# Turning the rows of a mixture-of-experts layer with transposing DMAs in place of TensorE, and standing the down projection two blocks behind

## The chip, the cores and the metric

One core of a Trainium2 chip runs the whole program. The metric is the device time of one execution in microseconds (us). The engines are TensorE (PE, with its weight load PEld), VectorE (DVE), ScalarE (ACT), GpSimd (POOL) and SyncE (SP), which computes nothing and issues DMAs. A copy is issued by SP, ACT or POOL and is carried by 16 DMA engines that all share.

## The reference

Thirty-two images of 96x96x3 go through a patch projection to 1152 tokens of width 256, one attention layer, and then the layer that the change touches:

```python
logits = xt @ gate_w.T
scores = softmax(logits); topk_w, topk_i = top_k(scores, 2)        # E = 8 experts, 2 per token
comb = zeros((T, E)).at[arange(T)[:, None], topk_i].add(topk_w)
for e in range(E):
    y = y + comb[:, e:e+1] * ((silu(xt @ w1[e]) * (xt @ w3[e])) @ w2[e])   # 256 -> 704 -> 256
y = y + (silu(x @ sw1) * (x @ sw3)) @ sw2                                   # shared expert, 384 wide
h = h + y          # xt, x: layernorm(h); everything in float32
```

## The kernel before

**Stages.** The program has one hand-written instruction stream per engine; semaphores order them. Patch projection and first layer norm fill the first 40 us, attention over 11 groups of 3 images follows to about 97 us, then output projection, second layer norm and router logits for 9 tiles of 128 tokens, then the routing arithmetic on DVE beside the shared expert (`s_up`, `s_down`, to 162 us), and last the loop over `BLOCKS` = 25 blocks of the experts.

**Blocks.** Each (token, expert) pair gets a slot; the slots of one expert are padded to whole blocks of 128. `row_of[:, b]` holds the token row of each slot of block b, `wts[:, b]` its weight, `blk[0, b]` its expert. The normalized tokens (`xh2`) are written once to the DRAM tensor `x2d`. POOL fetches the 128 rows of a block with an indirect DMA (`gather(b)`) into one of `AHEAD` = 4 buffers `xblk`, and adds the block's weighted result to the output rows with another (the scatter, an accumulating indirect DMA into `acc`).

**Precision.** Each float32 operand is split into a high and a low float16 half, and each product is three float16 matmuls (`passes`: high by low, high by high, low by high; the first, second and third are L835, L836 and L837). The weights of the experts are split on the chip too: 48 chunks of 352 or 384 KB, six per expert, are loaded by SP into staging buffers (`load_chunk`, L227), rounded to the high half by ACT (`chunk_hi`, L235), and the rest taken by DVE (`chunk_lo`, L241). Eight are done in attention, 20 beside the shared expert (`beside_tile`), 20 beside the first seven blocks (`beside_block`). A staging buffer is loaded again once the split of its last chunk is done.

**One block, by engine.** PE: `up(b)` (24 matmuls of 352 columns, L835 to L837, from `xT`), `bx(b + 1)` (2 float32 transposes of the next block's rows, L1023), `down(b - 1)` (18 matmuls of 256 columns, from `hidT`), `bturn(b)` (6 float32 transposes of the gated rows `hid`, L1065). ACT: `silu(b)` in two halves of 352 columns (L498), `bx_hi(b + 1)` (L479), `h_hi(b)` (L503, L505, L506). DVE: `mul(b)` in two halves (L784), `bx_lo(b + 1)` (L752), `y_ev(b - 1)` (L792), `h_lo(b)` (L797, L800, L801). POOL, whose order is what the text comes back to:

```python
            for b in range(BLOCKS):
                if b:
                    pool.wait_ge(s("acc_add"), 16 * b)
                pool.wait_ge(s("by_ev"), b + 1)
                pool.indirect_dma_start(acc, bass.IndirectOffsetOnAxis(row_of[:, b:b + 1], 0),
                                        ysb[:, b % 2, :], None, compute_op=ALU.add).then_inc(s("acc_add"), 16)
                if b + AHEAD < BLOCKS:
                    pool.wait_ge(s("bx_tr"), b + 1)
                    gather(b + AHEAD)
```

The scatter is L379, the gather L365. `by_ev` counts the blocks whose `y_ev` is done, `acc_add` the scatters that have landed (16 each), `by_mm` the blocks whose down projection is done.

Of the kernel before, what the change touches and what calls it, by code (L numbers as in the profile page):

```python
# [37 lines left out]
STAGE = 3 * D  # L38

# [6 lines left out]
LAST_MANY = 30  # L46
AHEAD = 4
# [8 lines left out]
def vit_moe(nc, x, w_proj, b_proj, pos_rows, w_att, gate_t, w1, w2, w3, sw1, sw2, sw3, out):  # L56

    ctx = ExitStack()
    with ctx:
# [6 lines left out]
        x2d = nc.dram_tensor("x2d", [TOK + P, D], F32, kind="Internal").ap()  # L66
# [5 lines left out]
        stage = sb("stage", [P, 2, STAGE])  # L72
        px = experts[:, 4 * 2 * WEXP:6 * 2 * WEXP].bitcast(F32)[:, 0:TILES * PD].rearrange("p (t d) -> p t d", t=TILES)
# [18 lines left out]
        xa = sb("xa", [P, DC * GPAD])  # L92
        x1T = xa[:, :].bitcast(F16).rearrange("p (h c t) -> p h c t", h=2, c=DC)
# [17 lines left out]
        bias_b = ob[:, 3 * D:4 * D]  # L111


        xblk = xh2[:, 0:AHEAD, :]
# [10 lines left out]
        eps = sb("eps", [P, 1])  # L125
        stats = sb("stats", [P, TILES, 6])
# [46 lines left out]
        for n in ("wproj_in0 wproj_in1 wproj_in2 w_in gate_in bias_in pos_in0 pos_in1 pos_in2 pos_in3 w_hi w_lo zero_done "  # L173
                  "pool_step ident_s consts fw_hi fw_lo h_mm h_res st ag sd rs xh x_tr x_hi x_lo "
                  "qk_mm qk_ev v_mm v_ev s_mm sq a_rdy o_mm o_raw o_turn o_r o_n oT_mm oT_s pad_z probs_z "
                  "op_mm op_res st2 ag2 sd2 rs2 xh2_s x2_tr x2_f lg_mm rt ex_s pre_mm sel_s ramp_s hot_s table_mm row_s x2_out blk_s "
                  "shared_in g_mm g_act g_mul y_mm y_add bx_tr bx_hi bx_lo bg0 bg1 ba0 ba1 bm "
                  "bh_tr bh_hi bh_lo by_mm by_ev acc_init acc_add pb_add").split():
            s(n)
# [5 lines left out]
        for i in range(STAGES):  # L185
            s(f"stage_in{i}")
# [3 lines left out]
        def expert_chunk(i):  # L190
# [12 lines left out]
            early[:, i * STAGE:(i + 1) * STAGE] for i in range(STAGES - 3)]  # L203
        assert (STAGES - 3) * STAGE <= WEXP

        def stage_of(i):
            if i < IN_ATTENTION or i >= LAST_MANY:
                return i % 3
            return (3 + i - IN_ATTENTION) % STAGES
# [50 lines left out]
        def _(sp):  # L260
# [25 lines left out]
        def _(pool):  # L286
# [14 lines left out]
            nc.gpsimd.memset(eps[:, :], LN_EPS)  # L301
            nc.gpsimd.memset(even[:, :], 0.0)
# [55 lines left out]
            pool.dma_start(x2d[TOK:TOK + P, :], xh2[:, 0, :]).then_inc(s("zero_done"), 16)  # L358
# [16 lines left out]
            for b in range(BLOCKS):  # L375
# [5 lines left out]
                if b + AHEAD < BLOCKS:  # L381
                    pool.wait_ge(s("bx_tr"), b + 1)
# [3 lines left out]
        def _(act):  # L386
# [14 lines left out]
            def std_dev(T, sfx):  # L401
                act.wait_ge(s("ag" + sfx), T + 1)
                nc.scalar.activation(std[:, T:T + 1], mv[:, T, 1:2], ACT.Sqrt, bias=eps[:, :]).then_inc(s("sd" + sfx), 1)
            act.wait_ge(s("consts"), 1)
            std_dev(0, "")
            act.dma_start(w_in, w_att).then_inc(s("w_in"), 16)
            act.dma_start(gateT[:, :, :], gate_t).then_inc(s("gate_in"), 16)
            for T in range(TILES):
# [4 lines left out]
                if T + 1 < TILES:  # L413
                    std_dev(T + 1, "")
# [37 lines left out]
            def x2_ev(T):  # L452
                act.wait_ge(s("x2_tr"), T + 1)
                nc.scalar.copy(x2T[:, T].rearrange("p c q -> p (c q)"), bank[4 + T % 2][:, 0:D]).then_inc(s("x2_f"), 1)
            std_dev(0, "2")
            o_evict(GROUPS - 1)
            for T in range(TILES + 1):
                if T:
                    x2_ev(T - 1)
                if T + 1 < TILES:  # L460
                    std_dev(T + 1, "2")
# [15 lines left out]
            def bx_hi(b):  # L477
                act.wait_ge(s("bx_tr"), b + 1)
                nc.scalar.activation(xT[:, 0].rearrange("p c q -> p (c q)"), bank[7][:, 0:D], ACT.Copy,  # L479
                                     scale=XS).then_inc(s("bx_hi"), 1)  # L480

# [8 lines left out]
            bx_hi(0)  # L490
            acc_init(TILES - 2)
            acc_init(TILES - 1)

# [7 lines left out]
            def h_hi(b):  # L501
                act.wait_ge(s("bh_tr"), b + 1)
                nc.scalar.activation(hidT[:, 0, 0:4, :].rearrange("p c q -> p (c q)"), bank[4][:, :], ACT.Copy,  # L503
                                     scale=HS).then_inc(s("bh_hi"), 1)
                nc.scalar.activation(hidT[:, 0, 4, :], bank[5][:, 0:P], ACT.Copy, scale=HS)  # L505
                nc.scalar.activation(hidT[0:HLAST, 0, 5, :], bank[5][0:HLAST, P:2 * P], ACT.Copy,  # L506
                                     scale=HS).then_inc(s("bh_hi"), 1)
            for b in range(E - 1):
                silu(b)
                bx_hi(b + 1)  # L510
                for i in beside_block(b)[:2]:
                    chunk_hi(act, i)
                h_hi(b)
                for i in beside_block(b)[2:]:
                    chunk_hi(act, i)
            with act.Fori(E - 1, BLOCKS - 1) as b:
                silu(b)
                bx_hi(b + 1)
                h_hi(b)
            silu(BLOCKS - 1)  # L520
            h_hi(BLOCKS - 1)

        @block.vector
        def _(dve):
# [225 lines left out]
            def bx_lo(b):  # L750
                dve.wait_ge(s("bx_hi"), b + 1)
                v.scalar_tensor_tensor(xT[:, 1].rearrange("p c q -> p (c q)"), bank[7][:, 0:D], XS,  # L752
                                       xT[:, 0].rearrange("p c q -> p (c q)"), ALU.mult,
                                       ALU.subtract).then_inc(s("bx_lo"), 1)

# [15 lines left out]
            for T in range(2, TILES):  # L771
                shared_tile(T)
                for i in beside_tile(T):
                    if i == beside_tile(TILES - 1)[0]:
                        bx_lo(0)
# [5 lines left out]
            def mul(b):  # L781
                for i in range(2):
                    dve.wait_ge(s(f"ba{i}"), b + 1)
                    ins = v.scalar_tensor_tensor(hid[:, i * HALF:(i + 1) * HALF], bank[2 * i + 1][:, 0:HALF],  # L784
                                                 1 / (XS * WS), gate[:, i * HALF:(i + 1) * HALF], ALU.mult, ALU.mult)
                ins.then_inc(s("bm"), 1)

            def y_ev(b, a, added):
                if added is not None:
                    dve.wait_ge(s("acc_add"), added)  # L790
                dve.wait_ge(s("by_mm"), b + 1)
                v.tensor_scalar(ysb[:, a, :], bank[6][:, 0:D], wts[:, bass.ds(b, 1)], 1 / (HS * WS),  # L792
                                ALU.mult, ALU.mult).then_inc(s("by_ev"), 1)

            def h_lo(b):
                dve.wait_ge(s("bh_hi"), 2 * b + 1)
                v.scalar_tensor_tensor(hidT[:, 1, 0:4, :].rearrange("p c q -> p (c q)"), bank[4][:, :], HS,  # L797
                                       hidT[:, 0, 0:4, :].rearrange("p c q -> p (c q)"), ALU.mult, ALU.subtract)
                dve.wait_ge(s("bh_hi"), 2 * b + 2)
                v.scalar_tensor_tensor(hidT[:, 1, 4, :], bank[5][:, 0:P], HS, hidT[:, 0, 4, :], ALU.mult, ALU.subtract)  # L800
                v.scalar_tensor_tensor(hidT[0:HLAST, 1, 5, :], bank[5][0:HLAST, P:2 * P], HS, hidT[0:HLAST, 0, 5, :],  # L801
                                       ALU.mult, ALU.subtract).then_inc(s("bh_lo"), 1)
            for b in range(E - 1):
                mul(b)
                bx_lo(b + 1)
                chunk_lo(dve, beside_block(b)[0])
                if b:
                    y_ev(b - 1, (b - 1) % 2, 16 * (b - 2) if b > 2 else None)
                chunk_lo(dve, beside_block(b)[1])
                h_lo(b)  # L810
                for i in beside_block(b)[2:]:
                    chunk_lo(dve, i)
            with dve.Fori(2, (BLOCKS - 5) // 2) as i:
                for a in (0, 1):
                    b = 2 * i + a + 3
                    mul(b)
                    bx_lo(b + 1)
                    y_ev(b - 1, a, 16 * (2 * i + a) + 16)
                    h_lo(b)
            for b in range(BLOCKS - 2, BLOCKS):  # L820
                mul(b)
                if b + 1 < BLOCKS:
                    bx_lo(b + 1)
                y_ev(b - 1, (b - 1) % 2, 16 * (b - 2))
                h_lo(b)
            y_ev(BLOCKS - 1, 0, 16 * (BLOCKS - 2))

        @block.tensor
        def _(pe):
# [190 lines left out]
            def bx(b):  # L1020
                pe.wait_ge(s(f"x_in{b % AHEAD}"), 16 * (b // AHEAD) + 16)
                for k in range(DC):
                    ins = t.transpose(bank[7][:, k * P:(k + 1) * P], xblk[:, b % AHEAD, k * P:(k + 1) * P], ident[:, :])  # L1023
                ins.then_inc(s("bx_tr"), 1)

# [7 lines left out]
            for T in range(TILES):  # L1033
# [4 lines left out]
                if T == TILES - 1:  # L1038
                    bx(0)
# [8 lines left out]
            def up(b):  # L1048
# [3 lines left out]
                pe.wait_ge(s("bx_lo"), b + 1)  # L1052
                for i in range(2):
                    for j, base in enumerate((W1, W3)):
                        for k in range(DC):
                            o = base + k * HID + i * HALF
                            ins = passes(bank[2 * i + j][:, 0:HALF], lambda h: xT[:, h, k, :],
# [3 lines left out]
            def bturn(b):  # L1061
# [68 lines left out]
```

## Time and profile before

| | us |
|---|---|
| median of 3 runs | 352.34 (349.14 to 352.42) |
| the profiled execution: its own time | 348.07 |
| its span, first to last instruction | 346.3 |
| PE busy | 310.1 (90%) |
| DVE busy | 206.8 (60%) |
| ACT busy | 145.3 (42%) |
| POOL busy | 87.3 (25%) |
| mean granted clock of TensorE | 0.974 |

The profiled execution has a time of its own, 1.8 us above its span. All durations below are of that execution, so sums are made against 346.3 and 348.07 and not against the median, which lies 4.3 us (1.2%) higher. Busy PE time is from modelled ends of pipelined matmuls; start-to-start distances are the better measure.

### The profile page before, as it was taken

What the parts mean: (1) busy time and instruction counts of PE and PEld (TensorE: products, weight loads), DVE (VectorE), ACT (ScalarE), POOL (GpSimd) and SP (SyncE); (2) the same over time, 40 slices, a digit from 0 to 9 for tenths busy, and PEclk for the clock granted to TensorE, in tenths of its full rate; (3) what the DMA queues carried; (4) which work ended last, traced back from release to release, by engine and by line L of the source; (5) the groups of instructions that cost most, each with busy time, mean ns of one, the idle gap of its engine ahead of it and who ended that gap; (6) DMA issues with size and microseconds to landing.
All of it is one profiled execution on the core that took longest, in us unless ns stands there. A gap on an engine that the chain in (4) does not pass through costs nothing.

```text
span 346.3 us, 7718 instructions
## 1 busy us (share of the span) xinstructions
PE 310.1 (90%) x2700; PEld 244.0 (70%) x2700; DVE 206.8 (60%) x500; ACT 145.3 (42%) x338; POOL 87.3 (25%) x144
## 2 busy tenths in 40 slices
PE   0989979999787989997789998999999999999970
PEld 0678768878576989996567775777777777777750
DVE  0278669988777595688867886444444444444430
ACT  0113289898523400568465664323233332332320
POOL 4860000000013002100014345224423432442221
PEclk9999999999999696999999999999999999999997
DMA  6980003350075100599167974222221231232121
GB/s 212 404 314 2 1 2 92 89 180 2 2 230 193 57 2 15 172 283 299 39 209 185 250 207 84 45 43 32 42 52 30 34 58 34 32 47 46 17 29 17
DMA packets 21600, 35.34 MB, mean 102 GB/s; under 512 B 2624, under 2 KB 14272, under 8 KB 21440
## 3 DMA queue, kind: packets, MB, share of 16 engines
q1 hardware_dynamic: 14080, 23.73, 21.6%
q0 software_dynamic: 5328, 8.00, 12.7%
q10 hardware_dynamic: 2160, 3.15, 2.6%
q8 instruction: 24, 0.39, 0.5%
q14 instruction: 8, 0.07, 0.1%
HBM read 28.98 MB, written 5.90 MB: 101 GB/s over the span
## 4 chain that ended last, share of the span: by engine, by line
PE 72%; DVE 11%; ACT 7%; DMA 5%; issue 2%; POOLq 1%; ACTq 0%; SPq 0%; DVEq 0%
PE bank L835 14%; PE bank L836 13%; PE bank L837 13%; PE bank L997 6%; PE bank L847 6%; PE bank L1065 5%; PE bank L1017 3%; PE bank L908 3%; PE bank L893 3%; ACT experts L235 2%; DVE experts L241 2%; PE bank L917 2%; DMA experts<-in_w_proj 2%; PE bank L1029 2%; ACT experts L430 1%
## 5 line engine op out<-in xcount | busy, mean ns | idle before, releaser
L835 PE MATMUL bank<-experts,fw 128*128 x350 | 103.7, 296 | 6.2 <-DVE fw L752 2.9
L836 PE MATMUL bank<-experts,fw 128*128 x350 | 103.4, 295 | 0.0
L837 PE MATMUL bank<-experts,fw 128*128 x350 | 103.4, 295 | 0.0
L379 POOL DMA_INDIRECT out<-fw,row_of x25 | 40.5, 1621 | 132.5 <-DVE fw L792 121.7
L835 PEld LDWEIGHTS bank<-experts,fw 128*128 128x128 f16 x350 | 34.0, 97 | 23.1 <-issue 12.9
L784 DVE SCALAR_TENSOR_TENSOR fw<-bank,fw 128x352 f32<-128x352 f32 x50 | 26.0, 522 | 38.7 <-ACT fw L498 38.7
L498 ACT ACTIVATE fw<-bank 128x352 f32<-128x352 f32 x50 | 23.0, 462 | 50.8 <-PE bank L837 47.2
L837 PEld LDWEIGHTS bank<-experts,fw 128*128 128x128 f16 x350 | 34.1, 97 | 11.9
L836 PEld LDWEIGHTS bank<-experts,fw 128*128 128x128 f16 x350 | 34.1, 97 | 10.9
L847 PE MATMUL bank<-experts 128*128 128x256 f32 x108 | 27.8, 414 | 8.0 <-DMA experts<-in_w_proj 8.0
L503 ACT ACTIVATE fw<-bank 128x512 f16<-128x512 f32 x25 | 14.9, 596 | 43.8 <-PE bank L1065 43.8
L365 POOL DMA_INDIRECT xh<-x2d,row_of x25 | 25.0, 1000 | 30.0 <-DVE row_of L730 22.7
L847 PEld LDWEIGHTS bank<-experts 128*128 128x128 f32 x108 | 21.8, 209 | 11.6 <-issue 8.0
L997 PEld LDWEIGHTS bank<-xa,shared_w 128*128 128x128 f32 x216 | 28.3, 210 | 0.5
L997 PE MATMUL bank<-xa,shared_w 128*128 128x128 f32 x216 | 28.5, 294 | 0.0
L362 POOL DMA_DIRECT2D x2d<-xh x9 | 4.9, 540 | 85.0 <-DVE xh L549 85.0
L797 DVE SCALAR_TENSOR_TENSOR fw<-bank,fw 128x512 f16<-128x512 f32 x25 | 17.2, 690 | 14.7 <-ACT fw L503 14.6
L590 DVE SCALAR_TENSOR_TENSOR experts<-experts,amask 108x432 f32<-108x432 f32 x44 | 24.4, 601 | 2.5 <-ACT experts L430 2.4
L241 DVE SCALAR_TENSOR_TENSOR experts<-stage,experts 128x704 f16<-128x704 f32 (+1 forms) x23 | 20.7, 904 | 7.5 <-ACT experts L235 6.8
L792 DVE TENSOR_SCALAR fw<-bank,wts 128x256 f32<-128x256 f32 x25 | 12.1, 482 | 22.0 <-PE bank L837 19.4
L430 ACT ACTIVATE experts<-bank,one 108x432 f32<-108x432 f32 x44 | 23.6, 624 | 1.6 <-PE bank L893 1.5
L1065 PE MATMUL bank<-ident,fw 128*128 128x128 f32 x150 | 21.8, 282 | 1.9 <-DVE fw L784 1.9
(158 smaller groups left out, 500.3 us busy)
## 6 DMA issues: line engine op xcount, KB each, us to landing
stage<-in_L_ffn_w SPq DMA_DIRECT2D x17, 352.0 KB, 4.0
experts<-in_L_ffn_w SPq DMA_DIRECT2D x10, 352.0 KB, 4.8
experts<-in_patches SPq DMA_DIRECT2D x9, 384.0 KB, 9.4
stage<-in_L_ffn_w SPq DMA_DIRECT2D x5, 384.0 KB, 3.5
xh<-in_L_ffn_w SPq DMA_DIRECT2D x5, 352.0 KB, 3.7
x2d<-xh POOLq DMA_DIRECT2D x10, 128.0 KB, 3.3
xh<-in_L_ffn_w SPq DMA_DIRECT2D x5, 256.0 KB, 3.3
shared_w<-in_L_ffn_sw SPq DMA_DIRECT2D x3, 384.0 KB, 4.9
```

The source lines that it names most:

```text
L241: nc.vector.scalar_tensor_tensor(expert_at(i // 6, 1, off, size), staged(i)[:, 0:size], WS, expert_at(i // 6, 0, off, size), ALU.mult, ALU ...
L365: pool.indirect_dma_start(xblk[:, b % AHEAD, :], None, x2d, bass.IndirectOffsetOnAxis(row_of[:, b:b + 1], 0)).then_inc(s(f"x_in{b % AHEAD} ...
L379: pool.indirect_dma_start(acc, bass.IndirectOffsetOnAxis(row_of[:, b:b + 1], 0), ysb[:, b % 2, :], None, compute_op=ALU.add).then_inc(s("a ...
L430: nc.scalar.activation(probs[0:GT, a, 4 * r:4 * r + 4, :], bank[2 + r][0:GT, 0:4 * GT].rearrange("p (h q) -> p h q", h=4), ACT.Square, bia ...
L590: v.scalar_tensor_tensor(pr, pr, 1.0, amask[0:GT, :].unsqueeze(1).to_broadcast([GT, 4, GT]), ALU.add, ALU.mult).then_inc(s("a_rdy"), 1)
L784: ins = v.scalar_tensor_tensor(hid[:, i * HALF:(i + 1) * HALF], bank[2 * i + 1][:, 0:HALF], 1 / (XS * WS), gate[:, i * HALF:(i + 1) * HALF ...
L835: t.matmul(psum, stat(0), lo, start=first, stop=False)
L836: t.matmul(psum, stat(0), hi, start=False, stop=False)
L837: return t.matmul(psum, stat(1), hi, start=False, stop=last)
L847: ins = t.matmul(bank[4 + T % 2][:, 0:D], px[:, T, k * P:(k + 1) * P], wproj_in[:, k * D:(k + 1) * D], start=k == 0, stop=k == PDC - 1)
L997: ins = t.matmul(bank[2 * (T % 2) + i][:, m * P:(m + 1) * P], shared_w[:, o:o + P], x2T[:, T, k, :], start=k == 0, stop=k == DC - 1)
L1065: ins = t.transpose(bank[4 + k // 4][0:m, (k % 4) * P:(k % 4 + 1) * P], hid[:, k * P:k * P + m], ident[:, :])
```

## The change

**The rows of x.** The second layer norm now gives rows that are already scaled by 256 (`eps_x`, a scale in the square root). ACT rounds each token tile to float16 once (`x2_high`), POOL subtracts (`x2_lo`), and `x2d` holds [high | low] as 512 float16 values per token, as many bytes as before. The gather therefore brings split rows. SP turns them with one transposing DMA per block (`turn_x`, 128x512 float16 into 4 squares of 128x128, two buffers). `bx`, `bx_hi` and `bx_lo` are gone.

**The gated rows.** `h_hi` and `h_lo` work on `hid` as it lies (704 columns, from SBUF and not from a transposed copy in PSUM) and write one row of 1408 float16 values: 704 high, the last 64 low, the first 640 low. SP turns it with one transposing DMA (`turn_hid`, 128x1408 into 11 squares). `bturn` is gone. The last high square then holds the 64 last high and the 64 last low columns, so `down` has 17 matmuls and not 18.

**The order.** PE runs `up(b)`, then `down(b - 2)`. `y_ev` stands two blocks behind as well. POOL's loop keeps its order; its wait on `bx_tr` becomes one on the turned rows (`x_t0`, `x_t1`).

**Weights.** From chunk 30 on six staging buffers are used (three of them in `shared_w` once the shared expert is done) instead of three, and from chunk 32 on SP issues the loads between the transposing DMAs.

```diff
+HL = 2 * HID
+LATE_STAGES = (1, 2, 8, 9, 10, 0)
...
@@ sync
                 if i == IN_ATTENTION + STAGES - 1:
                     sp.wait_ge(s("x2_out"), 16 * TILES)
                     sp.wait_ge(s("x2_f"), TILES)
+                if i == LAST_MANY + 2:
+                    break
                 load_chunk(sp, i)
+
+            def turn_x(b):
+                if b >= 2:
+                    sp.wait_ge(s("bg1"), b - 1)
+                sp.wait_ge(s(f"x_in{b % AHEAD}"), 16 * (b // AHEAD) + 16)
+                sp.dma_start_transpose(xT[:, b % 2], xblk[:, b % AHEAD, :]).then_inc(s(f"x_t{b % 2}"), 16)
+
+            def turn_hid(b):
+                sp.wait_ge(s("bh_lo"), b + 1)
+                if b >= 3:
+                    sp.wait_ge(s("by_mm"), b - 2)
+                sp.dma_start_transpose(hlT[:, b % 3], hl[:, b % 2, :]).then_inc(s(f"h_t{b % 3}"), 16)
+            turn_x(0)
+            turn_x(1)
+            sp.wait_ge(s("y_mm"), TILES)
+            for i in range(LAST_MANY + 2, LAST_MANY + 4):
+                load_chunk(sp, i)
+            for b in range(BLOCKS):
+                if b + 2 < BLOCKS:
+                    turn_x(b + 2)
+                turn_hid(b)
+                for i in range(LAST_MANY + 4 + 3 * b, min(CHUNKS, LAST_MANY + 7 + 3 * b)):
+                    load_chunk(sp, i)
@@ gpsimd
             for T in range(TILES):
-                pool.wait_ge(s("xh2_s"), T + 1)
-                pool.dma_start(x2d[tokens(T), :], xh2[:, T, :]).then_inc(s("x2_out"), 16)
+                pool.wait_ge(s("x2_hi"), T + 1)
+                nc.gpsimd.tensor_tensor(xhl[:, T, 1], xh2[:, T, :], xhl[:, T, 0], ALU.subtract).then_inc(s("x2_lo"), 1)
+                pool.wait_ge(s("x2_lo"), T + 1)
+                pool.dma_start(x2d[tokens(T), :], xhl[:, T].rearrange("p h d -> p (h d)")).then_inc(s("x2_out"), 16)
...
                 if b + AHEAD < BLOCKS:
-                    pool.wait_ge(s("bx_tr"), b + 1)
+                    pool.wait_ge(s(f"x_t{b % 2}"), 16 * (b // 2) + 16)
                     gather(b + AHEAD)
@@ scalar
+            def x2_high(T):
+                act.wait_ge(s("xh2_s"), T + 1)
+                nc.scalar.activation(xhl[:, T, 0], xh2[:, T, :], ACT.Copy).then_inc(s("x2_hi"), 1)
...
             def h_hi(b):
-                act.wait_ge(s("bh_tr"), b + 1)
...
+                if b >= 2:
+                    act.wait_ge(s(f"h_t{(b - 2) % 3}"), 16 * ((b - 2) // 3) + 16)
+                act.wait_ge(s("bm1"), b + 1)
+                nc.scalar.activation(hl[:, b % 2, 0:HID], hid, ACT.Copy, scale=HS).then_inc(s("bh_hi"), 1)
+
+            for b in range(BLOCKS):
+                silu(b)
+                h_hi(b)
+                if b < E - 1:
+                    for i in beside_block(b)[1:]:
+                        chunk_hi(act, i)
+                if b + 1 < E - 1:
+                    chunk_hi(act, beside_block(b + 1)[0])
@@ vector
+            def y_ev(b):
+                if b >= 2:
+                    dve.wait_ge(s("acc_add"), 16 * (b - 1))
                 dve.wait_ge(s("by_mm"), b + 1)
+                v.tensor_scalar(ysb[:, b % 2, :], bank[6 + b % 2][:, 0:D], wts[:, b:b + 1], 1 / (HS * WS),
                                 ALU.mult, ALU.mult).then_inc(s("by_ev"), 1)
             def h_lo(b):
+                dve.wait_ge(s("bh_hi"), b + 1)
+                v.scalar_tensor_tensor(hl[:, b % 2, HID:HID + HLAST], hid[:, HFULL:HID], HS, hl[:, b % 2, HFULL:HID],
+                                       ALU.mult, ALU.subtract)
+                v.scalar_tensor_tensor(hl[:, b % 2, HID + HLAST:HL], hid[:, 0:HFULL], HS, hl[:, b % 2, 0:HFULL],
                                        ALU.mult, ALU.subtract).then_inc(s("bh_lo"), 1)
+            for b in range(BLOCKS):
                 mul(b)
+                if b < E - 1:
+                    chunk_lo(dve, beside_block(b)[0])
                 h_lo(b)
+                if b >= 2:
+                    y_ev(b - 2)
+                if b < E - 1:
+                    for i in beside_block(b)[1:]:
+                        chunk_lo(dve, i)
+            y_ev(BLOCKS - 2)
+            y_ev(BLOCKS - 1)
@@ tensor
             def up(b):
...
-                pe.wait_ge(s("bx_lo"), b + 1)
+                pe.wait_ge(s(f"x_t{b % 2}"), 16 * (b // 2) + 16)
                 for i in range(2):
+                    if b:
+                        pe.wait_ge(s(f"bm{i}"), b)
...
             def down(b):
                 e = expert_of(b)
-                pe.wait_ge(s("bh_lo"), b + 1)
+                if b >= 2:
+                    pe.wait_ge(s("by_ev"), b - 1)
+                pe.wait_ge(s(f"h_t{b % 3}"), 16 * (b // 3) + 16)
...
-            for b in range(BLOCKS):
-                up(b)
-                if b + 1 < BLOCKS:
-                    bx(b + 1)
-                if b:
-                    down(b - 1)
-                else:
-                    pe.wait_ge(s("y_add"), TILES)
-                bturn(b)
-            down(BLOCKS - 1)
+            for b in range(BLOCKS + 2):
+                if b < BLOCKS:
+                    up(b)
+                if b == 2:
+                    pe.wait_ge(s("y_add"), TILES)
+                if b >= 2:
+                    down(b - 2)
```

## Rows read from the trace of the kernel before

**Rows 1.** The page: busy time; the chain that ended last, by engine.

```profile
PE 310.1 (90%) x2700; PEld 244.0 (70%) x2700; DVE 206.8 (60%) x500; ACT 145.3 (42%) x338; POOL 87.3 (25%) x144
...
PE 72%; DVE 11%; ACT 7%; DMA 5%; issue 2%; POOLq 1%; ACTq 0%; SPq 0%; DVEq 0%
```

**Rows 2.** Stretches of PE: length, PE busy (instructions), granted clock, DMA share, GB/s.

```profile
109.00:113.00 4.00, 2.27 (x18) 1.00 0.19 69
113.00:120.00 7.00, 6.89 (x34) 0.52 0.23 70
...
162.50:165.20 2.70, 0.00 (x0) 1.00 0.74 254
218.00:326.00 108.00, 108.00 (x814) 1.00 0.25 39
338.00:341.50 3.50, 0.13 (x2) 1.00 0.00 0
342.00:346.00 4.00, 0.00 (x0) 0.50 0.18 25
```

**Rows 3.** Timeline of PE in one block: start, duration, line, shape [idle before].

```profile
280.66 0.31 PE L835 MATMUL bank<-experts,fw 128*128 x1
...
284.24 0.38 PE L1023 MATMUL bank<-ident,xh 128*128 128x128 f32 x2
...
284.46 0.27 PE L835 MATMUL bank<-experts,fw 128*128 x1
...
286.62 0.87 PE L1065 MATMUL bank<-ident,fw 128*128 128x128 f32 x6
...
287.33 0.31 PE L835 MATMUL bank<-experts,fw 128*128 x1
```

**Rows 4.** Timeline of ACT, DVE and POOL in the same block.

```profile
284.44 0.47 ACT L498 ACTIVATE fw<-bank 128x352 f32<-128x352 f32 x1 [1.33 <-PE bank L837]
...
284.94 0.53 DVE L784 SCALAR_TENSOR_TENSOR fw<-bank,fw 128x352 f32<-128x352 f32 x1 [1.27 <-ACT fw L498]
...
286.85 0.48 DVE L792 TENSOR_SCALAR fw<-bank,wts 128x256 f32<-128x256 f32 x1 [1.05 <-PE bank L837]
...
288.13 1.58 POOL L379 DMA_INDIRECT out<-fw,row_of  x1 [3.75 <-DVE fw L792]
...
290.02 0.99 POOL L365 DMA_INDIRECT xh<-x2d,row_of  x1 [0.30 <-issue]
```

**Rows 5.** Instructions of single lines: duration in ns, min/median/max.

```profile
L235 ACT ACTIVATE experts<-experts x15: 777/779/847, 140.2 to 169.7; 128x704 f16<-128x704 f32 x10, 128x768 f16<-128x768 f32 x5
...
L241 DVE SCALAR_TENSOR_TENSOR experts<-experts x15: 881/887/960, 141.0 to 170.6; 128x704 f16<-128x704 f32 x10, 128x768 f16<-128x768 f32 x5
```

**Rows 6.** Issue to landing, min/median/max: gather L365, scatter L379, `acc_init` L475, loads L227.

```profile
DMA to landing us min/median/max: 2.6/2.8/5.3
...
DMA to landing us min/median/max: 3.7/3.8/6.7
...
DMA to landing us min/median/max: 1.8/4.3/5.9
...
DMA to landing us min/median/max: 2.5/4.1/15.2
```

**Rows 7.** Groups by line: busy us, mean ns.

```profile
L800 DVE SCALAR_TENSOR_TENSOR fw<-bank,fw 128x128 f16<-128x128 f32 x25 | 7.0, 281 | 0.0
```

**Rows 8.** PE: the start of the block loop and stalls inside it.

```profile
165.30 0.32 PE L835 MATMUL bank<-experts,fw 128*128 x1 [2.88 <-DVE fw L752]
...
213.88 0.32 PE L835 MATMUL bank<-experts,fw 128*128 x1 [1.35 <-DVE experts L241]
```

**Rows 9.** DVE before the loop: the splits of chunks 22, 23 and 24.

```profile
160.90 0.96 DVE L241 SCALAR_TENSOR_TENSOR experts<-stage,experts 128x768 f16<-128x768 f32 x1 [0.18 <-ACT experts L235]
161.78 0.95 DVE L241 SCALAR_TENSOR_TENSOR experts<-xh,experts 128x768 f16<-128x768 f32 x1
162.64 0.89 DVE L241 SCALAR_TENSOR_TENSOR experts<-experts 128x704 f16<-128x704 f32 x1
```

**Rows 10.** The end: the last down projection and what follows it.

```profile
335.88 0.28 PE L835 MATMUL bank<-experts,fw 128*128 x1 [1.90 <-DVE fw L801]
...
338.24 0.48 DVE L792 TENSOR_SCALAR fw<-bank,wts 128x256 f32<-128x256 f32 x1 [2.52 <-DMA out<-fw,row_of]
```

More of the change, by code:

```diff
@@ L176, in vit_moe @@
                   "op_mm op_res st2 ag2 sd2 rs2 xh2_s x2_tr x2_f lg_mm rt ex_s pre_mm sel_s ramp_s hot_s table_mm row_s x2_out blk_s "
-                  "shared_in g_mm g_act g_mul y_mm y_add bx_tr bx_hi bx_lo bg0 bg1 ba0 ba1 bm "
-                  "bh_tr bh_hi bh_lo by_mm by_ev acc_init acc_add pb_add").split():
+                  "shared_in g_mm g_act g_mul y_mm y_add x2_hi x2_lo x_t0 x_t1 h_t0 h_t1 h_t2 bg0 bg1 ba0 ba1 bm0 bm1 "
+                  "bh_hi bh_lo by_mm by_ev acc_init acc_add pb_add").split():
             s(n)
@@ L184, in vit_moe @@
             s(f"x_in{i}")
-        for i in range(STAGES):
+        for i in range(STAGES + 3):
             s(f"stage_in{i}")
@@ L460, in _ @@
                 if T + 1 < TILES:
-                    std_dev(T + 1, "2")
+                    std_dev(T + 1, "2", XS ** -2, eps_x[:, :])
+                if T:
+                    x2_high(T - 1)
             act.wait_ge(s("rt"), 2)
@@ L783, in mul @@
                     dve.wait_ge(s(f"ba{i}"), b + 1)
[L784 to L790, printed above, removed]
+                    if i == 0 and b:
+                        dve.wait_ge(s("bh_hi"), b)
+                        dve.wait_ge(s("bh_lo"), b)
@@ L804, in _ @@
                 mul(b)
-                bx_lo(b + 1)
-                chunk_lo(dve, beside_block(b)[0])
-                if b:
-                    y_ev(b - 1, (b - 1) % 2, 16 * (b - 2) if b > 2 else None)
-                chunk_lo(dve, beside_block(b)[1])
-                h_lo(b)
[L811 to L819, printed above, removed]
@@ L1056, in up @@
                             o = base + k * HID + i * HALF
-                            ins = passes(bank[2 * i + j][:, 0:HALF], lambda h: xT[:, h, k, :],
+                            ins = passes(bank[2 * i + j][:, 0:HALF], lambda h: xT[:, b % 2, DC * h + k, :],
                                          expert_at(e, 0, o, HALF), expert_at(e, 1, o, HALF), k == 0, k == DC - 1)
                     ins.then_inc(s(f"bg{i}"), 1)
-            def bturn(b):
-                pe.wait_ge(s("bm"), b + 1)
-                for k in range(HC):
-                    m = P if k < HC - 1 else HLAST
-                    ins = t.transpose(bank[4 + k // 4][0:m, (k % 4) * P:(k % 4 + 1) * P], hid[:, k * P:k * P + m],
-                                      ident[:, :])
-                ins.then_inc(s("bh_tr"), 1)
@@ new lines, in down @@
+                pe.wait_ge(s(f"h_t{b % 3}"), 16 * (b // 3) + 16)
+                psum, turned = bank[6 + b % 2][:, 0:D], hlT[:, b % 3]
+                for k in range(HC - 1):
+                    o = W2 + k * D
+                    passes(psum, lambda h: turned[:, HC * h + k, :], expert_at(e, 0, o, D), expert_at(e, 1, o, D),
+                           k == 0, False)
+                o = W2 + (HC - 1) * D
+                t.matmul(psum, turned[0:HLAST, HC - 1, :], expert_at(e, 1, o, D)[0:HLAST], start=False, stop=False)
@@ L1085, in _ @@
+                t.matmul(psum, turned[:, HC - 1, :], expert_at(e, 0, o, D), start=False, stop=True).then_inc(s("by_mm"), 1)
+            for b in range(BLOCKS + 2):
+                if b < BLOCKS:
+                    up(b)
+                if b == 2:
                     pe.wait_ge(s("y_add"), TILES)
-                bturn(b)
-            down(BLOCKS - 1)
+                if b >= 2:
+                    down(b - 2)
 _INS = ["patches", "w_proj", "L0_tok_b_proj", "pos", "w_att", "gate",
```

98 lines of the change are left out of this document (27 added, 71 removed).

## The prediction

> **What bounds the kernel now.** I read the busy times and the chain that ended last, then the stretches, then one block. PE is busy for 90% of the span and has 72% of the chain [rows 1]. Over the 108 us from 218 on it never rests, at full clock [rows 2]. In one block, `up` takes 3.58 us (280.66 to 284.24), the two transposes of x 0.22, `down` 2.16, the six transposes of `hid` 0.71: 6.67 us [rows 3]. The loop starts at 165.30 and loses about 1 us at each of blocks 0 and 1 and 1.35 before block 7 [rows 8]; nothing else stalls. So the loop is bound by PE, and the last `down` ends near 338.1 (335.88 plus 2.2) [rows 3, 10].
>
> **What the change takes from PE.** 0.22 + 0.71 of transposes and one of 18 matmuls of `down` (about 0.11): 1.04 us a block. A block of `up` and `down` without a wait would be 3.58 + 2.05 = 5.63 us.
>
> **What it takes and adds elsewhere.** ACT loses the split of x and does `h_hi` as one 704-column instruction, 0.78 us by the chunk splits of that width from SBUF [rows 5]. DVE's `h_lo` is 64 and 640 columns: 128 columns cost 0.28 [rows 7] and 704 0.89 [rows 5], about 1.05 ns a column over 0.15, so 0.21 + 0.82 = 1.03 us. ACT needs 0.94 + 0.78 us a block, DVE 1.06 + 1.03 + 0.48: neither is a bound; three chunks beside a block add 2.3 and 2.7 us, still below the time of a block found here. `x2_high` and `x2_lo` stand before the routing arithmetic, long before the gathers; I cost them at nothing, and at most 9 times 0.4 us on ACT if its waits there were used up.
>
> **The path I think decides: the rows of x.** POOL's loop keeps its order. The gather of block b + 4 stands behind the scatter of block b, which waits for `y_ev(b)`, which waits for `down(b)`. Before, `down(b)` ran beside block b + 1, nearly two blocks ahead of `bx(b + 4)`. Now it runs after `up(b + 2)`, and between it and `up(b + 4)` lies one block, 5.63 us. In that time there must fit, counted from u, the end of `up(b + 2)`:
> - half two of `silu` starts 0.20 later and half two of `mul` ends at u + 1.23 [rows 3, 4]; `h_hi` then ends at u + 2.05 and `h_lo` at u + 3.15. `y_ev(b)` stands behind `h_lo(b + 2)` on DVE, so it starts at u + 3.17, though `down(b)` was done at u + 2.05. It ends at u + 3.65.
> - 0.80 us lie between the end of `y_ev` and the scatter instruction, 1.89 more to the start of the gather (287.33, 288.13, 290.02) [rows 4]: u + 6.34. The gather lands 2.8 us after its start [rows 6]: u + 9.14.
> - SP wakes and issues `turn_x(b + 4)`, the copy lands, PE wakes: 0.2 plus the landing X.
>
> So `up(b + 4)` starts 3.58 + 9.34 + X = 12.92 + X after `up(b + 2)`: two blocks in 12.92 + X, where the old kernel needs 13.34. Any X over 0.4 us makes the loop slower. Inside a pair the second block follows the first without a gap, and before the next pair PE stands idle for 12.92 + X - 11.26 = 1.66 + X.
>
> **X.** No row shows a transposing DMA. The nearest are 128 KB copies: out of SBUF at best 1.8 us (`acc_init`), the accumulating scatter with many pieces 3.8 [rows 6]. The transposing copy writes small pieces too, but adds nothing; I take 3.0, with 1.8 and 3.8 as ends. A pair then takes 15.9 us (14.7 to 16.7), 7.96 a block against 6.67. For the 352 KB of `turn_hid` the ends are 2.5, the fastest load, and 2.75 times the scatter, 10.4 [rows 6]; I take 4.5. It is issued right behind `turn_x(b + 2)` and has until the end of `up(b + 2)`, X + 3.6 away, so it costs nothing below about 6 us. `h_hi(b + 2)` needs it too, 1.3 us later. SP's order matters here: `turn_hid(b)` is queued behind the wait for the gathered rows of block b + 2, though its own data has long been there.
>
> The Trainium skill, "Advanced Engine Details and Errata", section X-Bar Transpose (TRN2), says that transposing DMAs are as fast as regular ones. By that rule X would be the 1.8 to 2.0 of a plain 128 KB copy, and the sum about 10 us less; no row shows it yet.
>
> **The clock.** With X = 3.0 the gap before each pair is 4.7 us. Gaps of 2.7 us left the clock at its upper level (2.4 GHz); after 3.5 us without work it was still there, and by 342 it had fallen to the lower (1.2 GHz); after thin work it fell once at 113 and stayed there for 7 us [rows 2]. A whole `up` at half clock would cost a pair 3.58 us. Between 0 and 3.58 I take 1.2 a pair, as a gap little longer than 3.7 us should meet the fall in some pairs and lose part of an `up` in each.
>
> **The sum, from 165.30.**
> - Start: `turn_x(0)` stands on SP behind the load of chunk 31, which waits for the split of chunk 23, done at 162.7 [rows 9]. Issue near 163.2 and, with the DMA engines 0.74 busy [rows 2], landing after 3.6: `up(0)` at 166.8, +1.5.
> - Blocks 0 to 3: two `up` alone, then the full pace; but chunk 34 is issued only behind `turn_hid(0)` (about 8.5 us in), lands 4.1 later [rows 6], and its rounding stands before `silu(2)` on ACT. With `y_ev(0)` at 17 and 9.5 us from there to x landed and turned, `up(4)` starts 27 us after `up(0)`. The old kernel takes 27.0 as well (4 times 6.67 and the two stalls [rows 3, 8]). No change.
> - `up(4)` to `up(24)`: ten pairs, 159 + 12 for the clock + 3 for chunk loads that hold up `silu` in blocks 4 to 6 = 174. The old kernel needs 20 times 6.67 and the 1.5 stall: 135. So +39.
> - Tail: from the start of the last `up`, 3.58 + 3.15 + 0.2 + 4.5 + 2.05 = 13.5; before, from 327.3 to 338.1, 10.8. So +2.7.
>
> Sum +43: span 389.5, time 391 on the scale of the profiled execution (348.07). The runs shown scatter by 1%, so I put the median at 390 too.
>
> **Rivals.**
> - *The gap is hidden and PE's saving is real (faster).* The mechanism is the one of the change: x always lies turned before `up`, and a block takes 5.63. The place is `up(b + 4)`'s wait, the price 25 times 1.04 gained, less the tail and start: 346.3 - 26 + 1.5 + 2.7 - 3.4 (the old stalls) = 321 span, 323. It decides only if y to x, from `down`'s end to x turned, fits in 5.63 us. For it speaks nothing but a full PE; against it that scatter, gather and landing alone take 5.5 from the end of `y_ev` [rows 4, 6]. 0.05.
> - *Half clock in every pair.* Each first `up` of a pair runs at 1.2 GHz: 36 and not 12, +24: 415. For it speaks a gap longer than the idle time after which the clock fell at the end [rows 2]; against it the gaps of 2.7 and 1.9 that it stood [rows 2, 10], and that an uneven start may split the gap over both blocks. 0.10.
> - *The DMA queue is the bound.* If transposing costs per piece and each copy is done before the next moves, 3.8 + 10.4 = 14.2 us a block by the scatter's rate: 25 blocks 355 against 173, span 530. For it: many small pieces; against it: nothing in the trace says that they are slow without an addition. 0.08. The Trainium skill, "VectorE: DVE Perf Modes", section The three transpose paths, gives 1309 ns for one 128x128 square by DMA and 390 on TensorE, and its rules prefer TensorE where PSUM will do; 15 squares one after the other would be an estimate of 19.6 us a block and some 670 in all. No row here bears it out.
> - *The gather loop as forecast*, with X between its ends and the clock in between: 362 (X = 1.8, no loss: 147 in place of 171 and an earlier start) to 408. 0.77.
>
> **How the numbers follow.** The time is the likeliest case's, 390; its own range 362 to 408. With the half-clock case and X at its upper end the range goes to 425 (0.87 held on paper, less some for a wrong size of the start). Within 1% is about what a measurement of this kernel can tell from no change: 349 to 356 would need X below 1.8 and all else at its best, 0.02. Faster 0.05, slower 0.93.
>
> **What the profile would show.** If I am right: PE's first matmul of every second `up` from block 4 on has idle time in front of it, released by a transposing DMA; POOL's gather starts about 3.2 us after `y_ev` starts; `y_ev` starts right behind the second part of `h_lo`; two blocks take near 16 us; L1023 and L1065 are gone. The distance from the issue of `turn_x` to its landing is X. If PE waits in `down` for `turn_hid`, the bound is the transposing copy and the forecast is too low; if PE has no idle time, the gather path was mis-read and the gain is real.

## The result and the profile after

The changed kernel takes 397.03 us (median of 4 runs, 396.21 to 398.04) against 351.05 for the kernel before: ratio 1.133, 95% interval 1.125 to 1.141. The profiled execution took 396.73 us, its span is 394.8. The forecast was 390 with a range of 362 to 425. Ratios in this text compare runs within 1.5% of the fastest of the same kernel; of experiment 2 only one run is (384.27 us), so it has no ratio, and its trace is of a run 1.8% above that one.

The page after, in the order of [rows 1]: busy times, then the chain that ended last.

```profile
PE 308.3 (78%) x2475; PEld 227.3 (58%) x2475; DVE 196.1 (50%) x450; ACT 137.9 (35%) x272; POOL 95.0 (24%) x154
...
PE 42%; DMA 19%; DVE 17%; ACT 9%; issue 6%; POOL 4%; SPq 1%; POOLq 0%; ACTq 0%; DVEq 0%
...
L846 PE MATMUL bank<-experts,fw 128*128 x200 | 72.1, 360 | 51.5 <-DMA fw<-xh 36.9
```

PE held 72% of the chain and holds 42%; DMA, DVE and POOL have come in. The last line is the first matmul line of `up` with the idle time ahead of it, most of it ended by the transposing DMA of x.

PE in one pair of blocks of the changed kernel, against [rows 3] (start, duration, line, [idle before]):

```profile
295.71 0.32 PE L846 MATMUL bank<-experts,fw 128*128 x1 [3.66 <-DMA fw<-xh]
...
301.04 0.27 PE L846 MATMUL bank<-experts,xa 128*128 x1
...
303.10 0.31 PE L846 MATMUL bank<-experts,fw 128*128 x1
...
306.68 0.27 PE L846 MATMUL bank<-experts,xa 128*128 x1
...
308.63 0.28 PE L1078 MATMUL bank<-experts,xa 128*128 x1
...
312.65 0.32 PE L846 MATMUL bank<-experts,fw 128*128 x1 [3.75 <-DMA fw<-xh]
```

The pair takes 16.9 us (295.71 to 312.65). The first `up` takes 5.33 (to 301.04), the second 3.58 (303.10 to 306.68); the second block follows with no gap, and then PE stands for 3.75 us. From `up(13)` on the waits before each pair are 3.6 to 4.4 us.

The rest of the same pair, against [rows 4]:

```profile
303.32 0.82 DVE L824 SCALAR_TENSOR_TENSOR ob<-fw,ob 128x640 f16<-128x640 f32 x1
304.05 0.48 DVE L817 TENSOR_SCALAR fw<-bank,wts 128x256 f32<-128x256 f32 x1
...
305.33 1.58 POOL L416 DMA_INDIRECT out<-fw,row_of  x1 [8.34 <-DVE fw L817]
...
307.22 0.99 POOL L402 DMA_INDIRECT xh<-x2d,row_of  x1 [0.30 <-issue]
...
310.12 1.19 SPq L296 DMA_TRANSPOSE fw<-xh  x1
...
311.40 1.42 SPq L302 DMA_TRANSPOSE xa<-ob  x1
```

From the end of `up` at 301.04: `y_ev` starts at + 3.01 right behind the split (forecast 3.17), the gather at + 6.18 (6.34), `turn_x` is issued at + 9.08 (9.14, and a part of the 0.2 for waking), `up` starts at + 11.61. The transposing DMA lands in the 2.4 us between.

Issue to landing (min/median/max) of `turn_x` L296, `turn_hid` L302, gather and scatter; the last two stand beside [rows 6]:

```profile
DMA to landing us min/median/max: 2.4/2.4/6.1
...
DMA to landing us min/median/max: 3.5/3.5/6.0
...
DMA to landing us min/median/max: 2.7/2.9/6.2
...
DMA to landing us min/median/max: 3.7/3.9/6.5
```

Stretches of PE as in [rows 2] (length, busy, granted clock, DMA share, GB/s): the gaps, the first `up` of two pairs, and the work between.

```profile
292.00:295.50 3.50, 0.05 (x1) 1.00 0.31 75
296.00:300.00 4.00, 4.00 (x18) 0.57 0.86 139
300.00:309.00 9.00, 8.91 (x66) 1.00 0.44 73
309.00:312.50 3.50, 0.00 (x0) 1.00 0.31 70
313.00:317.00 4.00, 4.00 (x17) 0.58 0.76 136
```

After each gap the granted clock is at its lower level for about 3.5 us, in the first `up` (in the gap itself these rows still show 1.00): that is the 5.33 against 3.58.

**Where the 48.5 us of span went.** By the starts of `up` on the two traces: to `up(0)` 171.1 against 165.3, +5.8; `up(0)` to `up(4)` 28.5 against 27.0, +1.5; `up(4)` to `up(24)` 172.3 against 135, +37.3; from there to the end of the last `down` 14.0 against 10.8, +3.2. Sum 47.8.

Of the 37.3, the eight pairs from `up(8)` on give 27.9 (134.6 against 106.7, 16.8 a pair against 13.34): 2.0 a pair at full clock (15.3, measured in experiment 3) are 16 and the lower clock, 1.75 a pair, 14. That is 2 more than was lost, as the first two of the eight, with shorter waits, take 16.0 and 16.1. The two pairs from `up(4)` to `up(8)` give 9.4 (37.6 against 28.3). There PE also waits 4.2 and 2.3 us for splits of the weights on DVE (L250), so these pairs are not the gather loop alone.

The start of the loop in the changed kernel: its first matmul, and PE in the 5.8 us from there.

```profile
171.14 0.47 PE L846 MATMUL bank<-experts,fw 128*128 x1 [7.16 <-DMA fw<-xh]
...
171.20:177.00 5.80, 5.80 (x21) 0.50 0.29 110
```

The last matmul of the shared expert ended at 163.99, where it ended at 162.4 before. So 1.6 of the 5.8 us arise ahead of the loop, and the rest is the wait of 7.2 us for `turn_x(0)`, against 2.9. After that wait `up(0)` runs at the lower clock and takes 6.5 us (to 177.65) and not 3.58.

### The profile page after: what moved, and what is told of

The parts are those of the page before. It is cut to its first block, busy times and chain, and to the rows that moved or that the text cites. A ratio compares the mean times of both kernels' runs of the same rounds, so it can differ in the third digit from the quotient of the medians.

```text
span 394.8 us, 7169 instructions
## 1 busy us (share of the span) xinstructions
PE 308.3 (78%) x2475; PEld 227.3 (58%) x2475; DVE 196.1 (50%) x450; ACT 137.9 (35%) x272; POOL 95.0 (24%) x154
## 4 chain that ended last, share of the span: by engine, by line
PE 42%; DMA 19%; DVE 17%; ACT 9%; issue 6%; POOL 4%; SPq 1%; POOLq 0%; ACTq 0%; DVEq 0%
PE bank L846 7%; PE bank L847 7%; DMA xh<-x2d,row_of 7%; PE bank L848 7%; DMA fw<-xh 6%; PE bank L858 5%; PE bank L1008 4%; POOL out L416 4%; DVE ob L824 3%; ACT ob L542 3%; DMA shared_w<-in_L_ffn_w 2%; PE bank L1028 2%; PE bank L919 2%; DVE fw L809 2%; PE bank L904 2%
## 5 line engine op out<-in xcount | busy, mean ns | idle before, releaser
L846 PE MATMUL bank<-experts,fw 128*128 x200 | 72.1, 360 | 51.5 <-DMA fw<-xh 36.9
L416 POOL DMA_INDIRECT out<-fw,row_of x25 | 42.3, 1690 | 178.6 <-DVE fw L817 173.6
L847 PE MATMUL bank<-experts,fw 128*128 x200 | 72.1, 360 | 0.0
L848 PE MATMUL bank<-experts,fw 128*128 x200 | 71.5, 358 | 0.0
L846 PEld LDWEIGHTS bank<-experts,fw 128*128 128x128 f16 x200 | 22.1, 111 | 68.9 <-issue 55.2
L846 PE MATMUL bank<-experts,xa 128*128 x125 | 34.8, 278 | 2.5 <-DMA xa<-ob 2.5
L847 PE MATMUL bank<-experts,xa 128*128 x125 | 34.8, 278 | 0.0
L848 PE MATMUL bank<-experts,xa 128*128 x125 | 34.7, 277 | 0.0
L847 PEld LDWEIGHTS bank<-experts,fw 128*128 128x128 f16 x200 | 22.1, 110 | 14.9 <-issue 0.2
L848 PEld LDWEIGHTS bank<-experts,fw 128*128 128x128 f16 x200 | 22.3, 112 | 13.7
L1008 PEld LDWEIGHTS bank<-xa,shared_w 128*128 128x128 f32 x216 | 27.9, 207 | 0.5
L397 POOL TENSOR_TENSOR experts<-xh,experts 128x256 f16<-128x256 f32 x9 | 6.1, 681 | 81.9 <-ACT experts L495 81.9
L542 ACT ACTIVATE ob<-fw 128x704 f16<-128x704 f32 x25 | 19.7, 790 | 16.6 <-DVE fw L809 16.6
L824 DVE SCALAR_TENSOR_TENSOR ob<-fw,ob 128x640 f16<-128x640 f32 x25 | 20.5, 819 | 0.0
```

The costliest lines, as they stand in the source:

```text
L542: nc.scalar.activation(hl[:, b % 2, 0:HID], hid, ACT.Copy, scale=HS).then_inc(s("bh_hi"), 1)
L824: v.scalar_tensor_tensor(hl[:, b % 2, HID + HLAST:HL], hid[:, 0:HFULL], HS, hl[:, b % 2, 0:HFULL], ALU.mult, ALU.subtract).then_inc(s("bh_ ...
L846: t.matmul(psum, stat(0), lo, start=first, stop=False)
L847: t.matmul(psum, stat(0), hi, start=False, stop=False)
L848: return t.matmul(psum, stat(1), hi, start=False, stop=last)
L1008: ins = t.matmul(bank[2 * (T % 2) + i][:, m * P:(m + 1) * P], shared_w[:, o:o + P], x2T[:, T, k, :], start=k == 0, stop=k == DC - 1)
```

## The experiments

My theory was the one of the prediction: the gather stands behind the scatter, two blocks late. The rivals were that transposing DMAs or their queue bound the loop, and that the lower clock costs nothing. The kernel before ran again beside each set: median 351.02 us beside 1 to 4, 348.72 beside 5, 6 and 9, 349.35 beside 7 and 8. An experiment N stands as eN in the expectations, except 7 (e8), 8 (e9) and 9 (e7).

**1. The gather ahead of the scatter.**

```diff
             for b in range(BLOCKS):
+                if b + AHEAD < BLOCKS:
+                    pool.wait_ge(s(f"x_t{b % 2}"), 16 * (b // 2) + 16)
+                    gather(b + AHEAD)
                 if b:
                     pool.wait_ge(s("acc_add"), 16 * b)
...
-                if b + AHEAD < BLOCKS:
-                    pool.wait_ge(s(f"x_t{b % 2}"), 16 * (b // 2) + 16)
-                    gather(b + AHEAD)
```

> POOL issues the gather of block b + 4 ahead of the scatter of block b and no longer behind it; nothing else is changed, every transposing DMA stays. My theory (the rows of x come late because their gather stands behind the scatter, two blocks late): x then has three blocks of time, PE never waits for it, a block takes 5.63 us. From up(4) to up(24) the changed kernel took 172 us (199.6 to 371.9); this one should take 113 to 120, and the span should be 394.8 - 55 = 335 to 345 us. Rival (the transposing DMAs or their queue are the bound): no change, over 390 us.

Measured 351.09 us against 351.02 before: ratio 0.998 (0.988 to 1.007); span 349.9. `up(4)` to `up(24)` took 130 us (197.0 to 327.1), not 172. The rival as put (no change) is out: all transposing DMAs are still there. But I had said 113 to 120. Blocks run at 5.65 us, and then PE waits again; the chain at such a place:

```profile
234.76 5.45 DMA xh<-x2d,row_of
240.27 3.94 DMA fw<-xh
...
261.44 5.41 DMA xh<-x2d,row_of
266.91 4.58 DMA fw<-xh
```

A gather that starts 1.2 us after a `turn_hid` (233.58, 234.76) lands after 5.4 us and not 2.8, the next `turn_x` after 3.9 to 4.6 and not 2.4. The gather of `up(11)` (the first two lines) still stands behind the scatter of block 6, and its path begins with the end of `up(8)` at 228.57. From there PE has 13.4 us of work; the path took 15.8, of which 4.2 are the two late landings. Without them it would have fitted.

**2. `y_ev` ahead of the split on DVE.**

```diff
-                h_lo(b)
                 if b >= 2:
                     y_ev(b - 2)
+                h_lo(b)
```

> The changed kernel with DVE's y_ev(b - 2) put ahead of h_lo(b). My theory: the gather's chain begins at the later of down's end and h_lo's end; y_ev then starts 0.7 to 0.8 us earlier and each pair of blocks is shorter by that, ten pairs 7 to 8 us; the idle gap falls from 4.0 to 3.2 us, and if the half clock goes with it another 1.75 us a pair: 370 to 387 us of span. Rival (the gather does not set the pace): no change at 395.

Span 389.2, just above the 370 to 387 that I had said; median 393.37 us, runs 384.27 to 396.06, a scatter that leaves the ratio to the kernel before open. The step itself shows: where `up` ended at 295.52, `y_ev` starts at 297.86, + 2.34 and not + 3.01. Seven pairs, from 244.95 to 356.85, take 16.0 us each; the same seven of the changed kernel, 245.24 to 364.14, take 17.0. That is 1.0 a pair, but not all of it is the earlier `y_ev`: two of the seven pairs (one is 291.93 to 307.11, 15.2 us) ran their first `up` at the full clock, which is 3.5 us, 0.5 a pair. The five others take 16.4 us, 0.6 less than in the changed kernel, near the 0.7 of the step. Why the lower clock was gone in just these two is not shown.

**3. Filler matmuls in the gap.**

```diff
+                if 4 <= b < BLOCKS:
+                    for _ in range(8):
+                        t.matmul(bank[4][:, :], expert_at(0, 0, 0, P), expert_at(0, 0, 0, 512), start=True, stop=True)
                 if b < BLOCKS:
                     up(b)
```

> The changed kernel with 8 matmuls of 512 columns (about 1.7 us, into a PSUM bank that nobody reads) ahead of every up from block 4 on: pure extra work on PE, 21 times 1.7 = 36 us of it. My theory: PE has 4.0 us of idle time in a pair of blocks and loses 1.75 us more to the half clock that the idle time brings on; the extra work fits into the idle time, the clock stays up, and a pair takes 15.3 and not 16.9 us: span 375 to 385. Rival (PE's own work is what counts, or the half clock costs nothing): 395 to 431.

386.13 us (381.16 to 388.60), ratio 1.097 (1.086 to 1.107), span 379.2: 168 matmuls more, and about 11 us less than the changed kernel. The first line is this kernel from 218 to 360, the second the changed kernel from 245 to 372:

```profile
218.00:360.00 142.00, 135.72 (x892) 1.00 0.58 104
...
245.00:372.00 127.00, 100.35 (x616) 0.89 0.51 90
```

From 218 on the clock is never lowered (before that it was, in `up(4)` for one), and a pair takes 15.35 us (308.69 to 324.04), as 12.92 + 2.4 says. The gain from the clock is real, and smaller in sum than ten times 1.75: the seven pairs from `up(9)` on take 15.5 us each and not 17.0. Some are longer than 15.35 (324.04 to 340.05, 16.0) because the gather is late: from its start at 326.43 to `turn_x` at 330.13 are 3.7 us, in the pair before 3.0 (318.46 to 321.43).

**4. The kernel before with three buffers.**

```diff
-AHEAD = 4
+AHEAD = 3
```

> The kernel before, with 3 and not 4 buffers of gathered rows, so the gather of block b + 3 stands behind the scatter of block b. It has no transposing DMA. My theory: the same loop closes there. From the end of down(b) to the landed gather are 6.3 us, of which bturn and up hide 4.3; then bx and down take 2.4: a block takes 8.8 and not 6.67 us, 20 blocks 43 us more: span 380 to 392. Rival (only the transposing DMAs make the loop slow): 346.

431.44 us (one run beside the others), span 429.3. The loop closes without any transposing DMA, and the rival (346) is out. The size was missed by about 40: 429 against 380 to 392. Stretches:

```profile
287.00:324.00 37.00, 28.62 (x179) 0.91 0.18 29
...
218.00:400.00 182.00, 142.46 (x898) 0.91 0.19 35
```

In the steady blocks PE waits 2.1 us a block for the gather. A block at full clock takes 9.24 us (from `bx` at 314.21 to 323.45), 0.5 more than worked out, as `down` starts 0.76 and not 0.22 after `bx` when PE comes out of a wait. And the waits of 2.1 us a block are enough to lower the clock in two blocks of three, which then take 10.7 to 10.9 (`down` 3.6 to 3.8 in place of 2.2). I had counted no such loss. The three blocks from 187.96 to 223.23 take 11.8 us each, with waits of 2.8 to 3.2 us and the lower clock.

**5. Six buffers**, the order as in the changed kernel:

```diff
-AHEAD = 4
+AHEAD = 6
```

> The changed kernel with AHEAD = 6 and not 4 buffers of gathered rows; POOL's order is as changed. The gather of block b + 6 stands behind the scatter of block b, so the loop closes over four blocks: 9.2 + 2.4 us of path and even 3 us more from a gather and a transposing DMA that meet in the queue (5.4 and 3.9 us to landing where e1 stalled) fit into four times 5.63 less one up. My theory: from block 7 on PE waits for nothing, block time 5.65, up(7) to up(24) 96 us (108 in e1, 142 in the changed kernel); blocks 0 to 6 as in e1, paced by the weight loads; span 336 to 342. Rival (the DMA queue, loaded with transposing DMAs, is what held e1 back): the stalls of e1 stay wherever the gather is issued, 348 to 352.

340.35 us (337.68 to 343.46), ratio 0.974 (0.966 to 0.982), span 339.4. From 226 to 324 PE never rests:

```profile
226.00:324.00 98.00, 98.00 (x716) 1.00 0.77 126
```

Blocks take 5.65 us, though the DMA share, 0.77, is higher than the 0.51 of the changed kernel. What SP waited for ahead of `turn_x` in the whole execution (us in total, times, longest), in the changed kernel and with six buffers:

```profile
SPq L295 <- DMA xh<-x2d,row_of: 115.0, 21, 8.3
...
SPq L295 <- DMA xh<-x2d,row_of: 0.9, 1, 0.9
```

The landings are slower than in the changed kernel (from 226 to 324 the gather 3.5 us, `turn_x` 3.8 in the median and 5.2 at most) and all hidden. One constant takes back all of the loss in these blocks, and the saving of 1.0 us a block is there.

**6. `down` one block behind.**

```diff
-            for b in range(BLOCKS + 2):
+            for b in range(BLOCKS + 1):
                 if b < BLOCKS:
                     up(b)
-                if b == 2:
+                if b == 1:
                     pe.wait_ge(s("y_add"), TILES)
-                if b >= 2:
-                    down(b - 2)
+                if b >= 1:
+                    down(b - 1)
```

(and `y_ev` the same on DVE)

> The changed kernel with down and y_ev one block behind and not two; four buffers, POOL's order and all transposing DMAs as changed. Then the gather of block b + 4 has one block more. What is late now is the turned gated rows: 3.0 us from the end of up to the split, 3.5 to landing, 0.2 of waking, against 5.63 of cover. My theory: two blocks take 6.7 + 5.63 = 12.3 us, 6.2 a block where nothing else stalls, so standing two behind gains 0.5 us a block and costs 2.8 through POOL's order; from up(4) to up(24) 124 to 132 us against 172, span 345 to 356. Rival (turned rows cannot be had one block behind): 9 us a block, over 395.

388.70 us, ratio 1.114 (1.107 to 1.121), span 386.7: a miss, and nearer to the rival. What SP waited for, and the order of DVE and SP at one block:

```profile
SPq L295 <- DMA xh<-x2d,row_of: 99.7, 21, 7.0
...
306.47 0.82 DVE L824 SCALAR_TENSOR_TENSOR ob<-fw,ob 128x640 f16<-128x640 f32 x1
308.09 1.19 SPq L296 DMA_TRANSPOSE fw<-xh  x1
...
309.37 1.40 SPq L302 DMA_TRANSPOSE xa<-ob  x1
```

The split ends at 307.29; its transposing DMA stands behind `turn_x` of two blocks later and goes out 2.1 us late, of which 0.8 are the wait for the gathered rows and 1.3 the issue of `turn_x`. The prediction had noted that order and costed it at nothing, which held two blocks behind. Two more kernels tell the order from the load of the queue.

**7. As 6, with six buffers (`AHEAD = 6`).**

> As e6 (down one block behind) with six buffers of gathered rows. e6 missed my 345 to 356: it took 387. Its trace has SP waiting 100 us for gathered rows, and turn_hid(b) stands behind that wait: split at 307.3, turn_x issued at 308.1, turn_hid at 309.4. Theory A (SP's order: the gated rows wait for x rows of two blocks later): with x never late, turn_hid follows its split at once, a block takes 6.2 us, up(4) to up(24) 124 to 130, span 343 to 352. Theory B (the turned gated rows land late because the DMA queue is loaded): 370 or more.

361.34 us, ratio 1.040 (1.032 to 1.048), span 358.3. Sixteen blocks take 106.2 us (230.04 to 336.19), 6.6 each. In one pair, the end of an `up`, the next `up`, the `down` that waited and the `up` behind it:

```profile
240.75 0.27 PE L845 MATMUL bank<-experts,xa 128*128 x1
243.22 0.32 PE L845 MATMUL bank<-experts,fw 128*128 x1 [0.24 <-issue]
247.63 0.28 PE L845 MATMUL bank<-experts,xa 128*128 x1 [0.65 <-DMA xa<-ob]
249.95 0.32 PE L845 MATMUL bank<-experts,fw 128*128 x1
```

**8. As 6, with SP's order changed.**

```diff
             for b in range(BLOCKS):
+                turn_hid(b)
                 if b + 2 < BLOCKS:
                     turn_x(b + 2)
-                turn_hid(b)
```

> As e6 with four buffers, and SP issues turn_hid(b) ahead of turn_x(b + 2). Theory A: the gated rows wait for nothing of x any more, and x has three blocks of time for 9.2 + 2.4 us and a meeting of DMAs in the queue: 6.2 to 6.6 us a block with a few stalls, span 345 to 362. Theory B: as e6, 380 or more.

362.60 us, ratio 1.039 (1.032 to 1.047), span 360.8; from `up(8)` to `up(24)` 6.5 us a block, where experiment 6 took 7.7. Against experiment 6 the two take back 28 and 26 us of the 40 that it lost to the kernel before: SP's order was the cause of most of its loss. Experiment 7 still missed its range by 6 us. Most of the step from 6.2 to 6.6 us a block can be read in the rows above. From the end of `up` to the `down` of its block are 6.9 us (240.75 to 247.63) and not 6.7, and a `down` that comes out of a wait takes 2.3 (to 249.95) and not 2.05. With an `up` of 3.6 that makes 12.8 us for two blocks, 6.4 each. The rest, longer waits in some pairs (up to 2.4 us in 7 and 1.7 in 8, where 0.6 to 1.1 is usual), is not explained. With the rows of x on time, standing two blocks behind is then worth 0.9 us a block: 5.65 in experiment 5 against 6.5 and 6.6.

**9. Six buffers, and the first two turns ahead of the late weight loads.**

```diff
             for i in range(IN_ATTENTION, CHUNKS):
+                if i == 24:
+                    turn_x(0)
+                    turn_x(1)
...
-            turn_x(0)
-            turn_x(1)
             sp.wait_ge(s("y_mm"), TILES)
```

> As e5, and the transposing DMAs of blocks 0 and 1 stand ahead of the load of chunk 24 on SP's queue and no longer behind the load of chunk 31. In the changed kernel turn_x(0) was issued at 164.8 and landed at 171 beside the weight loads, 8.5 us after the shared expert's last matmul. My theory: up(0) starts at 163 to 165, 6 to 8 us earlier, but the splits of the weights, which pace blocks 0 to 6, may take half of that back: span 330 to 338, below both kernels. Rival (the weights pace those blocks anyway): span as e5.

333.71 us (333.11 to 336.39), ratio 0.959 (0.952 to 0.965), span 334.4: the fastest of all, 4.1% below the kernel before. `up(0)` starts at 165.5 and not 172.8. Two stretches of it, blocks 0 to 7 and the rest:

```profile
162.00:222.00 60.00, 49.77 (x320) 0.94 1.00 242
222.00:320.00 98.00, 97.53 (x711) 1.00 0.77 127
```

The first is filled with DMA (share 1.00) and has nearly all of the idle time that is left in the loop, apart from 2.6 us ahead of the last `down` projections. By the two traces, of the 7.2 us gained at the start 2.2 were given back there (`up(8)` at 221.34 and not 226.41); the medians differ by 6.6.

## Why the prediction was right, point by point

- **The gather behind the scatter, two blocks late.** Right. Each link came within 0.2 us; moving the gather (1), more buffers (5) and fewer buffers in the old kernel (4) all show it.
- **X.** Over-sized: taken as 3.0 with ends 1.8 and 3.8, measured 2.4 in the steady blocks (3.8 in experiment 5, where it is hidden). `turn_hid` 3.5 against 4.5, and hidden as said. That transposing DMAs are as fast as regular ones (the Trainium skill, "Advanced Engine Details and Errata", X-Bar Transpose (TRN2)) is near what the rows show: 2.4 beside 2.0 for the plain 128 KB store to `x2d`, 3.5 beside 3.6 to 5.2 (medians of the groups) for loads of 352 KB. The 1309 ns that the Trainium skill gives for one 128x128 square ("VectorE: DVE Perf Modes", The three transpose paths) are no price per square here: 11 of them would be an estimate of 14.4 us, and 11 squares land in 3.5.
- **The clock.** Right in kind, short in size: 1.75 us and not 1.2, in every pair from `up(9)` on. That the pair came out so close is in part luck, as the errors in X and in the clock nearly cancel: 12.92 + 3.0 + 1.2 = 17.1 was forecast, 12.92 + 2.4 + 1.75 = 17.1 follows, 16.9 was measured.
- **The start.** The term that was furthest off: +1.5 forecast, +5.8 measured. `turn_x(0)` was issued at 164.8 (163.2 forecast) and landed after 6.1 us beside the weight loads (3.6). Experiment 9, where it is issued earlier, has `up(0)` at 165.5, right behind the shared expert.
- **Blocks 0 to 3, the stretch to block 24, the tail.** 28.5 (27), 172.3 (174), 14.0 (13.5). The sums are near, but two of them leave out what the clock did. `up(0)` at the lower clock cost 2.9 us that the prediction had at nothing. In the tail `turn_hid` landed 1.0 us sooner than taken, and the last `down`, at the lower clock behind a wait of 2.5 us, took 3.6 and not 2.05. The idle time ahead of every second `up`, ended by a transposing DMA, stands there from `up(11)` on, not from block 4: before that other blocks wait too, and at `up(6)` and `up(7)` it is the weights that they wait for.
- **SP's order.** Costed at nothing. That held two blocks behind, and did not one block behind (6, 7, 8).
- **The rivals.** The hidden gap did not come true as written but does with six buffers, at 340 us and not 323, as the start is late there too. The queue as a bound is out (1, 5). The lower clock is in the first `up` of a pair, as the rival had it, but it costs half of what the rival said: 1.75 and not 3.58.

## What to carry to other kernels

When a consumer is moved one block later, look at everything that is queued in program order behind its result: here the gather of a later block stood behind a scatter that had nothing to do with it, and depth and buffers that were enough for one block of lag were not for two. Count the loop from one step back to itself, link by link, and divide by the number of blocks it spans. Two more buffers took back more here than the reordering did (340 us against 351), and repeated idle times of 2 to 4 us on TensorE cost about half as much again, through the clock.

## What the runs showed of the hardware

- A 128 KB gather started 0.3 to 1.2 us after a transposing DMA of 352 KB landed in 5.3 to 5.4 us and not 2.8 (experiment 1); `turn_x` beside weight loads in 6.1 and not 2.4.
- Waits of 2.1 us in each block of 9 to 11 us lowered TensorE's clock in two blocks of three (experiment 4); waits of 2.1 to 4.4 us, one in each 17 us or so, did it in every pair of the changed kernel from `up(9)` on. Eight matmuls in each block kept it up from 218 on (experiment 3).
- The same wait ahead of `up(0)`, 2.88 us, left the clock up in the kernel before (granted clock 1.00 from 165.30 to 169.00) and lowered it in experiment 4 (0.50 from 164.70 to 166.50). So the length of the last wait alone does not tell whether it falls.
- An instruction that issues a transposing DMA keeps SP for 1.2 us (128 KB) or 1.4 us (352 KB).
